# Attention: the row maximum carried as a contraction row of q, and a new order of work on every engine

### Which function is being tuned?

```python
# x, ctx: (32, 128, 256)
def xattn(q, k, v, Wq, bq, Wk, bk, Wv, bv, Wo, bo):        # layer 1; layer 0 has no bq, bk, bv but a key mask
    qh = (q @ Wq.T + bq).reshape(B, S, H, Hd).transpose(0, 2, 1, 3)
    kh = (k @ Wk.T + bk).reshape(B, S, H, Hd).transpose(0, 2, 1, 3)
    vh = (v @ Wv.T + bv).reshape(B, S, H, Hd).transpose(0, 2, 1, 3)
    scores = jnp.einsum('bhqd,bhkd->bhqk', qh, kh) / jnp.sqrt(jnp.float32(Hd))
    attn = jax.nn.softmax(scores, axis=-1)                  # subtracts the row maximum
    out = jnp.einsum('bhqk,bhkd->bhqd', attn, vh)
    return out.transpose(0, 2, 1, 3).reshape(B, S, D) @ Wo.T + bo

x = x + tanh(g_xattn[l]) * xattn(layernorm(x), ctx, ctx, ...)
x = x + tanh(g_ffn[l]) * moe(layernorm(x), ...)
```

### What does the change do?

- In every batch the 16 matmuls that add the negated maximum to the transposed scores are gone. The maxima (now float32) are transposed once by TensorE into unused columns of the `av` bank, scaled by 1/32768 to float16 on VectorE (`shrink`), and copied by a DMA into one more row of q (`max_row`); k has 32768 in that row, so that the product adds the maximum in the same matmul. The first product of scores leaves the row out.
- The order on all engines is new: scores, transposed scores and weighting alternate bank by bank; transposed scores now come two slots after the scores (one before), weighting three (two), the turn and projection of the output four (three).
- The next group's projections on TensorE lie in slots 0 to 3 in single pieces (x turned in slot 0, q and k in slot 1, v in slots 2 and 3). The writes and reads of q and k move to slots 1 and 2 of the DMA queue, with the maximum's rows in the same queue.
- All four banks of p_lo are taken by GpSimd, none by VectorE.
- The copy of the statistics to their place is made once in a group, not once in a batch.

The diff, cut to its core (left out: the splitting of helpers into single pieces, `place` split into `place_q` and `place_k`, semaphore names, and one semaphore clear that moves to an earlier stage):

```diff
-    ROWS = KROWS + 1 if masked else KROWS
+    SCORE = KROWS + 1 if masked else KROWS
+    ROWS = SCORE + 1
...
-        neg_mx = a.sb("neg_mx", [P, 2, H], BF16)
+        neg_mx = a.sb("neg_mx", [P, 2, H], F32)
+        rows = a.sb("rows", [H, 2, S], F16)
...
+                def max_row(gr, bi):
+
+                    h, par = gr
+                    n = GB * (2 * h + par) + bi
+                    hold(sp, mx_done, n + 1, k.held[0])
+                    sp.dma_start(q_st[par][ROWS - 1:ROWS, :, :, :, bi * S:(bi + 1) * S]
+                                 .rearrange("r c q o n -> r (c q o) n"), rows[:, bi % 2, :])\
+                        .then_inc(row_in[bi % 2], 16)
+
                 def project(gr):
                     if masked:
                         load_ctx(gr)
-                    place(gr)
+                    sp.wait_ge(consts, 2)
+                    keep(gr, 0)
+                    place_q(gr)
+                    keep(gr, 1)
+                    place_k(gr)
+                    if masked:
+                        load_ctx((0, 1))
 
                 def both(nxt, cur, prev, after):
-                    if nxt is not None:
-                        project(nxt)
+                    for s in range(GB):
+                        if nxt is not None and s == 2:
+                            keep(nxt, 1)
+                        staged(max_row, cur, prev, s, 1)
+                        if masked and after is not None and s == 1:
+                            load_ctx(after)
+                        if nxt is not None and s == 1:
+                            keep(nxt, 0)
+                        if nxt is not None and s == 2:
+                            place_q(nxt)
+                            place_k(nxt)
...
-                        for j in range(1, 4):
-                            staged(low_probs, cur, prev, s, 1, j)
-                            if j == 1 and s == 0 and masked and nxt is not None:
-                                ctx_low(nxt)
-                        if s == 1 and after is not None:
+                        staged(low_probs, cur, prev, s, 4, 3)
+                        for j in range(3):
+                            staged(low_probs, cur, prev, s, 3, j)
+                        if s == 1 and masked and nxt is not None:
+                            ctx_low(nxt)
+                        if s == 2 and after is not None:
                             centre_x(after)
...
+                                                  q_st[par][0:SCORE, c, quad, odd, bi * S:(bi + 1) * S],
+                                                  k_st[par][0:SCORE, c, quad, bi * S:(bi + 1) * S],
+                                                  start=True, stop=True)
                         mm.then_inc(s_full, 1)
 
                 def scores_t(gr, bi, banks):
                     h, par = gr
                     n = GB * (2 * h + par) + bi
-                    if banks[0] == 0:
-                        pe.wait_ge(s_max, 4 * n + 4)
+                    if 0 in banks:
+                        pe.wait_ge(row_in[bi % 2], 16 * (2 * (2 * h + par) + bi // 2 + 1))
                     for j in banks:
                         wait_pos(pe, exp_done, 4 * n + j - 1)
                         out = score_t[j % 2]
                         for pair in range(2):
                             c, quad, _ = head(4 * j + 2 * pair)
-                            nc.tensor.matmul(out[:, pair * 2 * S:(pair + 1) * 2 * S],
-                                             k_st[par][:, c, quad, bi * S:(bi + 1) * S],
-                                             q_st[par][:, c, quad, :, bi * S:(bi + 1) * S],
-                                             start=pair == 0, stop=False, skip_group_check=True)
-
-                            for odd in range(2):
-                                i = 2 * pair + odd
-                                mm = nc.tensor.matmul(out[:, i * S:(i + 1) * S],
-                                                      neg_mx[:, n_par(bi), 4 * j + i:4 * j + i + 1].to_broadcast([P, P]),
-                                                      k.ident_bf[:], start=False, stop=True, skip_group_check=True)
+                            mm = nc.tensor.matmul(out[:, pair * 2 * S:(pair + 1) * 2 * S],
+                                                  k_st[par][:, c, quad, bi * S:(bi + 1) * S],
+                                                  q_st[par][:, c, quad, :, bi * S:(bi + 1) * S],
+                                                  start=True, stop=True)
                         mm.then_inc(st_full, 1)
...
-                def weigh(gr, bi):
+                def weigh(gr, bi, js):
                     h, par = gr
                     n = GB * (2 * h + par) + bi
-                    if bi == 0:
-                        pe.wait_ge(work_done, FILLS * (2 * h + par) + 8)
-                    wait_pos(pe, o_done, n)
-                    for j in range(4):
-                        if j == 0:
-                            pe.wait_ge(plo_done[0], n + 1)
-                        else:
-                            pe.wait_ge(plo_done[1], 3 * n + j)
+                    if js[0] == 0:
+                        if bi == 0:
+                            pe.wait_ge(work_done, FILLS * (2 * h + par) + 8)
+                        wait_pos(pe, o_done, n)
+                        pe.wait_ge(mx_done, min(n + 3, B) if isinstance(n, int) else n + 3)
+                    for j in js:
+                        pe.wait_ge(plo_done, 4 * n + j + 1)
...
+                def turn_max(gr, bi):
+                    h, par = gr
+                    n = GB * (2 * h + par) + bi
+                    pe.wait_ge(s_max, 4 * n + 4)
+                    wait_pos(pe, o_done, n - 2)
+                    nc.tensor.transpose(av[0:H, 3 * S:4 * S], neg_mx[:, bi % 2, :], k.ident[:])\
+                        .then_inc(mx_full, 1)
 
                 def both(nxt, cur, prev, after):
                     for s in range(GB):
-                        staged(scores, cur, prev, s, 0, (0, 1))
-                        staged(scores_t, cur, prev, s, 1, (0, 1))
-                        staged(turn_o, cur, prev, s, 3)
-                        staged(weigh, cur, prev, s, 2)
-                        if s == 0 and nxt is not None:
-                            turn_x(nxt)
-                        staged(scores, cur, prev, s, 0, (2, 3))
-                        if s > 0:
-                            project_step(nxt, s)
-                        staged(scores_t, cur, prev, s, 1, (2, 3))
+                        if s == 1:
+                            project_qk(nxt, 0, 0)
+                        staged(scores_t, cur, prev, s, 2, (0,))
                         if s == 0:
-                            project_step(nxt, s)
-                        staged(project_o, cur, prev, s, 3)
-
+                            turn_x(nxt, 0)
+                        staged(scores, cur, prev, s, 0, (0,))
+                        staged(scores_t, cur, prev, s, 2, (1,))
+                        staged(turn_max, cur, prev, s, 1)
+                        if s == 2:
+                            project_v(nxt, 0)
+                        staged(scores, cur, prev, s, 0, (1,))
+                        if s == 1:
+                            project_qk(nxt, 0, 1)
+                        if s == 3:
+                            project_v(nxt, 1)
+                        staged(turn_o, cur, prev, s, 4)
+                        if s == 0:
+                            turn_x(nxt, 1)
+                        staged(scores_t, cur, prev, s, 2, (2,))
+                        staged(weigh, cur, prev, s, 3, (0,))
+                        staged(scores, cur, prev, s, 0, (2,))
+                        staged(weigh, cur, prev, s, 3, (1,))
+                        if s == 1:
+                            project_qk(nxt, 1, 0)
+                        staged(weigh, cur, prev, s, 3, (2,))
+                        staged(scores, cur, prev, s, 0, (3,))
+                        staged(scores_t, cur, prev, s, 2, (3,))
+                        staged(weigh, cur, prev, s, 3, (3,))
+                        staged(project_o, cur, prev, s, 4)
+                        if s == 1:
+                            project_qk(nxt, 1, 1)
+
+                pe.wait_ge(consts, 2)
...
                 def both(nxt, cur, prev, after):
                     for s in range(GB):
+                        if s == 0:
+                            x_high(nxt, 0)
+                            x_high(nxt, 1)
+                        if s == 1:
+                            qk_hi(nxt, 0, 1)
+                        staged(exponentials, cur, prev, s, 2, (2,))
+                        if s == 1:
+                            qk_hi(nxt, 1, 0)
+                        staged(exponentials, cur, prev, s, 2, (3,))
+                        if s == 0:
+                            ctx_high(nxt)
+                            qk_hi(nxt, 0, 0)
+                        if s == 1:
```

(181 more changed lines are left out.)

28 lines of the change are left out of this document (13 added, 15 removed).

### What did one profiled run look like?

The page is one execution under the profiler, slowest core; times in us unless marked ns, Lnnn a source line. Parts: engine busy times, 40 slices in busy tenths (PEclk is TensorE's granted clock), DMA queues, the critical chain, the costliest instruction groups (busy, mean ns, idle before and its releaser), DMA issues. The chain is left out here.

```text
span 1542.6 us, 40372 instructions
## 1 busy us (share of the span) xinstructions
PE 1344.6 (87%) x14068; PEld 1077.4 (70%) x14068; DVE 971.0 (63%) x2216; ACT 947.4 (61%) x1899; POOL 631.9 (41%) x480
## 2 busy tenths in 40 slices
PE   0489899977999956989999569999799999999997
PEld 0277778865666634777778446666588888888886
DVE  8278788976666744877889875555344444444443
ACT  2276677745777733666678356666466666666664
POOL 6255666521555541655556307710022222323222
PEclk9899999966999977999999579999899999999998
DMA  7445453303500005433342129976787778878782
GB/s 219 96 97 100 102 118 84 71 1 113 159 0 0 0 7 110 91 71 70 70 97 44 55 84 316 311 251 201 256 245 216 239 225 236 236 232 239 218 247 69
DMA packets 125910, 215.78 MB, mean 140 GB/s; under 512 B 17060, under 2 KB 106854, under 8 KB 113767
## 3 DMA queue, kind: packets, MB, share of 16 engines
q1 hardware_dynamic: 110240, 197.28, 44.2%
q0 software_dynamic: 14304, 16.93, 5.8%
q10 hardware_dynamic: 1256, 0.03, 0.1%
HBM read 149.14 MB, written 66.89 MB: 140 GB/s over the span
## 5 line engine op out<-in xcount | busy, mean ns | idle before, releaser
L413 POOL TENSOR_TENSOR att_p_lo<-att_p_f,att_p_hi 128x512 f16<-128x512 f32 x192 | 223.9, 1185 | 222.1 <-ACT att_p_hi L652 222.1
L1572 POOL DMA_INDIRECT out<-exp_y,exp_dest x78 | 120.9, 1550 | 330.5 <-issue 292.9
L1653 ACT ACTIVATE exp_h_f<-exp_hid,exp_b 128x256 f32<-128x256 f32 x312 | 148.1, 475 | 161.2 <-PE exp_hid L264 129.4
L1702 DVE TENSOR_TENSOR exp_h_lo<-exp_h_f,exp_h_hi 128x256 f16<-128x256 f32 x312 | 129.7, 426 | 166.3 <-ACT exp_h_hi L1655 166.3
L718 DVE TENSOR_REDUCE att_neg_mx<-att_score 128x4 bf16<-128x512 f32 x256 | 163.9, 682 | 40.9 <-PE att_score L498 40.9
L651 ACT ACTIVATE att_p_f<-att_score_t 128x512 f32<-128x512 f32 x256 | 154.5, 603 | 30.4 <-PE att_score_t L520 29.8
L262 PE MATMUL exp_hid<-exp_xt_hi,exp_w 128*128 128x256 f16 x624 | 171.1, 274 | 1.9 <-DMA exp_w<-w_split 1.9
L263 PE MATMUL exp_hid<-exp_xt_lo,exp_w 128*128 128x256 f16 x624 | 171.1, 274 | 0.0
L262 PE MATMUL exp_out<-exp_w,exp_h_hi 128*128 128x256 f16 x624 | 170.7, 274 | 0.3 <-DVE exp_h_lo L1702 0.2
L264 PE MATMUL exp_hid<-exp_xt_hi,exp_w 128*128 128x256 f16 x624 | 171.0, 274 | 0.0
L264 PE MATMUL exp_out<-exp_w,exp_h_lo 128*128 128x256 f16 x624 | 170.4, 273 | 0.0
(11 more groups left out here) (266 smaller groups left out, 3963.4 us busy)
## 6 DMA issues: line engine op xcount, KB each, us to landing
exp_w<-w_split SPq DMA_DIRECT2D x78, 1024.0 KB, 5.2
qk<-att_qk SPq DMA_DIRECT2D x32, 512.0 KB, 5.1
disp_raw<-L_w SPq DMA_DIRECT2D x16, 1024.0 KB, 8.9
w_split<-disp_cut SPq DMA_DIRECT2D x16, 1024.0 KB, 5.2
early_q_st<-qk SPq DMA_DIRECT2D x96, 128.0 KB, 4.3
att_k_st<-qk SPq DMA_DIRECT2D x48, 256.0 KB, 4.1
sorted<-ffn_blank SPq DMA_DIRECT2D x1, 10140.0 KB, 33.8
exp_xg<-sorted SPq DMA_DIRECT2D x39, 260.0 KB, 3.7
```

The costliest lines, as they stand in the source:

```text
L413: nc.gpsimd.tensor_tensor(p_lo[:, bi % 2, j, :], p_f[:, j, :], p_hi[:, bi % 2, j, :], ALU.subtract).then_inc(plo_done[1], 1)
L1653: nc.scalar.activation(h_f[:, f % SLOTS, :], hid[f % SLOTS][:, 0:TILE], ACT.Gelu_apprx_tanh, bias=b1[par][:, f:f + 1])
```

### What were the times without the change?

| | |
|---|---|
| median of 3 runs | 1542.05 us (1541.98 to 1545.08) |
| the profiled execution's own time | 1544.36 us |
| its span, which all shares refer to | 1542.6 us |
| granted TensorE clock, mean | 0.934 of full speed |
| busy over the span: TensorE, VectorE, ScalarE, GpSimd | 1344.6, 971.0, 947.4, 631.9 us |
| copies of q into its layout (`early_q_st<-qk`), 96 of 128 KB, issue to landing | 4.3 us median |
| copies of k (`att_k_st<-qk`), 48 of 256 KB, issue to landing | 4.1 us median |

### What was predicted before the run?

The prediction took TensorE to bound attention, busy 29.4 of 31.6 us per group. Its terms, 50 + 10 - 12 = 48 us saved, gave 1494 us, 8 times in 10 between 1472 and 1524.

### Faster or slower?

New time over old: 1.011, so slower.

| | before | after |
|---|---|---|
| median | 1542.01 us (4 runs, 1540.09 to 1545.08) | 1559.95 us (4 runs, 1554.68 to 1560.45) |
| ratio after to before | | 1.011, 95% interval 1.0095 to 1.0125 |
| profiled execution, time and span | 1544.36, 1542.6 us | 1554.68, 1552.8 us |
| granted TensorE clock | 0.934 | 0.912 |

A forecast was written before the change was run, and what follows sets the result against it.

The forecast's parts named there:

- TensorE sheds 0.79 us per batch, 50 us in all: Attention, TensorE: 16 maximum matmuls leave (0.90 us), one transpose enters (0.11); net 0.79 us per batch, 50 over 64 batches.
- a group is then bound at 26.2 us by TensorE, with GpSimd at 25.2 close behind: Attention, per group: TensorE falls from 29.4 to 26.2 us, GpSimd rises from 20.5 to 25.2, not yet the limit.
- 10 us back from the bank-by-bank order: Attention: bank-by-bank order gives back 0.6 us of TensorE's 2.2 us idle in each of 16 groups, 10 us.
- 12 us off for a longer drain, GpSimd and the DMA of the row: Attention: one more slot of drain per layer, almost equal GpSimd and the row's DMA together cost 12 us.
- The strongest way to the other side: Row of maxima behind q/k copies in one DMA queue, 4 us late per group: 64 us, about 1556 us; slower 0.08.

### Why was the prediction wrong?

The forecast was 1494 us, faster by 48; measured were 1559.95 us against 1542.01, slower by 18.

- **Main cause of the missed gain.** The change puts all nine bulk copies of q and k for the next group (1.5 MB) into one stretch of the DMA queue late in a group, where before the six of q were issued 9 us ahead of the three of k. The stretch ends 4.4 us after TensorE has run out of other work. TensorE stood 61.0 us in 17 waits for the row of maxima, at the group traced from 198.3 to 202.7 us, and ran the next 5.8 us at half clock. With the copies cut to a third (and the memsets moved) the period of a group fell from 32.2 to 26.0 us in layer 0 and from 31.0 to 27.2 in layer 1, and the time from 1560 to 1472 us. Some 64 to 66 us of that belong to waits and clock within the groups. That run cuts the amount copied and not its place. That the crowding is at fault is argued from the kernel before, which copied as much, landed k's copies in 4.1 us against 6.7 after (medians) and showed no such wait within the groups; no run put the copies alone back.
- **Second cause, which made a loss of it.** By the traces the groups of both layers together are 5.7 us shorter than before the change, so that what makes the kernel slower than before lies at the two starts of attention, 14.8 us longer. Two memsets of k's constant row, 3.47 us each, stand ahead of the row scales in each attention, and the row scales started 8.5 us later in layer 0. The forecast had no term for them, though they are in the diff. With them moved behind the row scales alone the kernel took 1551.6 us, 8.4 less, and the starts were still 7.9 us longer than before the change: the diff also has TensorE wait for both memsets ahead of its first product of attention, which then began at 49.8 us in layer 0, where it began at 45.2 before. No run takes that wait away.
- **Step: TensorE sheds 0.79 us per batch, 50 us in all.** Right. Two products of transposed scores follow each other in 0.22 us where the same pair with its four maximum matmuls took 0.45, and the transpose costs 0.11. With most of the copies gone TensorE is busy 25.0 us in a group, against 29.4 in the kernel before: 4.4 us less, where 3.2 was forecast. Where the other 1.2 us went isn't shown.
- **Step: a group is then bound at 26.2 us by TensorE, with GpSimd at 25.2 close behind.** With a third of the copies a group of layer 0 took 26.0 us. The number is met in part by luck, since TensorE was busy 25.0 of them and idle 1.0, and in the changed kernel it was never reached. GpSimd was busy 23.8 us in a group, less than forecast, and with all of p_lo on it the groups ran at 26.0, so that its added load isn't what was lost. With the first bank of p_lo back on VectorE the kernel took 1605 us, 45 more; in that trace ScalarE waits for VectorE.
- **Step: 10 us back from the bank-by-bank order.** The wait it could remove, 13.2 us of TensorE on p_lo, is down to 0.2 in the trace. What it was worth alone wasn't tried.
- **Step: 12 us off for a longer drain, GpSimd and the DMA of the row.** This is the term that failed. The row's wait alone came to 61 us of idle, and the half clock comes on top, as do the memsets, for which there was no term at all. The forecast never set the time at which nine relocated copies end against the time at which the next slot needs them. The queue's rows before the change had the spacing that was given up: q's copies at 215.6 us, k's at 224.5, with time to drain between them.
- **The strongest way to the other side**, the row late behind the bulk copies for 64 us and a time of 1556, named the size (61 us of idle, 1560), but only half of the mechanism, and was left with the 0.08 of the chances that "slower" had. That 1556 came so near is in part luck: the sum is the time before, less 50 for TensorE's work, plus 64 for the row, and has neither the half clock nor the memsets in it. The place in the queue isn't it: with the row sent from ScalarE's own queue the time was 1560.06 us and the wait 62.3. The row alone isn't it either: with its wait taken away TensorE stopped for q and k instead, 77.2 us in 16 waits where it had been 25.5 in 2, and the time fell by 21 us only. A better place for one set of copies doesn't do it: with q's copies ahead of k's write the time was 1590 us, and in that trace the write of k and all behind it moved back.
- **Open.** No kernel here spreads all nine copies so that they land in time. Taking the 1472 us and giving back the 13.6 us that smaller copies save at the two starts, my estimate for such a kernel is 1486 us; how much of the groups' gain a full set of copies would leave isn't shown.

### What carries over to other kernels?

When a change moves transfers as well as work, write down for each buffer when its last copy lands and when its reader gets there, in us of one period; a sum of engine times doesn't show it. A small transfer that starts while bulk copies run can be as late as they are: here it was so from either of two queues. Where two inputs are late together, taking one wait away shows the other and not the gain: shrink the common cause to find what both are worth. And look at what the diff adds ahead of the first instruction of a stage, waits for constants too: here moving the work behind the scales gave back about half, since the wait stayed in front.

### What did the runs show of the hardware?

- A row of 4 KB landed in 1.6 us at the quickest, in 1.7 us in the median with a third of the bulk copies, and in up to 7.5 us beside all of them, from a queue with nothing ahead of it. From the queue that it shared with them it took up to 8.5 us. At the group traced there, where it took 6.9 us, the DMA engines were 84 to 97% busy at 150 to 167 GB/s. The copies of k, 256 KB each, landed in 4.1 us (median) with q's 9 us ahead of them and in 6.7 right behind q's.
- TensorE, idle for 4.4 us after work at full clock, came back at a granted clock of 0.50 (1.2 GHz) for 5.8 us. At the full level that much work takes half of it, so that each late landing cost up to 2.9 us more than the trace shows as idle. In the kernel with a third of the copies the clock was 1.00 from 112 to 242 us and from 592 to 728 us, five groups of each layer, and TensorE had no wait longer than 1.7 us there.
- A memset of 4096 float16 elements in each partition took 3.47 us on VectorE on two partitions and on one alike, 0.85 ns for each element of a partition. In the setup a memset of 4096 uint32 elements on 96 partitions took 3.47 us too, and one of 384 on 128 partitions 0.38 us. The Trainium skill, VectorE: DVE Perf Modes, Zero memsets can be issued as uint32 (trn2), says that a memset takes one cycle for each element whatever its type; the traces agree in that neither the type nor the number of partitions made a difference.
